# Softmax attention: the second query projection and the output-weight split moved behind transposes and split of the probabilities

## What was changed

On TensorE the second query projection of the next unit is issued behind the transposes of pair 3, not ahead of them. On ScalarE the high parts of pairs 0 and 1 come ahead of the copy of the output weights, and that of pair 3 comes ahead of the squares of the first query tile and the copy of the second. On VectorE the low part of the output weights is made behind the low parts of all four pairs.

```diff
@@ TensorE
                     query(0, n + 1)
                 pe.wait_ge(done["pT"], 4 * n + 1)
                 probs_T(2, n)
-                if front:
-                    query(1, n + 1)
                 pe.wait_ge(done["pT"], 4 * n + 2)
                 probs_T(3, n)
+                if front:
+                    query(1, n + 1)
                 if front:
                     pe.wait_ge(done["kv"], n + 2)
                 values(0, n, odd)
@@ ScalarE
                 exps(3, n, first)
                 if front:
                     kv_part("kv_ctx", 1, n + 1, 1 - odd)
+                probsT_hi(0, n)
+                probsT_hi(1, n)
                 if pos == "start":
                     weights_hi("wo", g + 1)
-                probsT_hi(0, n)
-                probsT_hi(1, n)
                 if prep:
                     ctx_hi(n + 2)
                 if front:
                     copy_q(n + 1, 0)
                 probsT_hi(2, n)
+                probsT_hi(3, n)
                 if front:
                     square_q(n + 1, 0)
                     copy_q(n + 1, 1)
-                probsT_hi(3, n)
@@ VectorE
-                if pos == "start":
-                    weight_lo("wo", 4 * g + 4)
                 probsT_lo(0, n)
                 if front:
                     ctx_rows(n + 1)
                 probsT_lo(1, n)
                 probsT_lo(2, n)
                 probsT_lo(3, n)
+                if pos == "start":
+                    weight_lo("wo", 4 * g + 4)
```

More of the change, by code:

```diff
@@ L1328, in turn @@
                 probs_T(2, n)
+                pe.wait_ge(done["pT"], 4 * n + 2)
+                probs_T(3, n)
                 if front:
                     query(1, n + 1)
-                pe.wait_ge(done["pT"], 4 * n + 2)
-                probs_T(3, n)
                 if front:
```

## The computation

```python
q = rms_norm((x @ wq).reshape(B, L, 16, 128), q_norm_w)
k = rms_norm((x @ wk).reshape(B, L, 4, 128), k_norm_w)
v = (x @ wv).reshape(B, L, 4, 128)
k_ctx = rms_norm((ctx @ wk_ctx).reshape(B, T, 4, 128), k_norm_w)
v_ctx = (ctx @ wv_ctx).reshape(B, T, 4, 128)
q, k = rope(q), rope(k)
k_full, v_full = concat([k_ctx, k]), concat([v_ctx, v])   # each repeated for 4 heads
probs = softmax(q @ k_full.T / sqrt(128) + mask)
x = x + (probs @ v_full).reshape(B, L, 2048) @ wo
```

## The kernel as it stood

| what | value |
|---|---|
| median of 3 runs | 1873.45 us (1872.12 to 1877.05) |
| profiled execution, time and span | 1877.31 us, 1875.3 us |
| TensorE busy (matmuls) | 1711.7 us, 91% of the span |
| VectorE busy | 1234.4 us, 66% |
| ScalarE busy | 1040.3 us, 55% |
| GpSimd busy | 843.6 us, 45% |
| mean granted TensorE clock | 0.97 |

### Its profile

One profiled execution on the slowest core, in us unless ns is written; L12 is line 12 of the kernel. 1 busy time (PEld: TensorE's weight loads), 2 busy tenths in 40 slices (PEclk: granted clock), 3 DMA queues, 4 the chain that ended last, 5 costly groups with the idle time before them and its releaser, 6 DMA issues. The chain is left out here.

```text
span 1875.3 us, 30066 instructions
## 1 busy us (share of the span) xinstructions
PE 1711.7 (91%) x10212; PEld 1384.4 (74%) x10244; DVE 1234.4 (66%) x2293; ACT 1040.3 (55%) x2096; POOL 843.6 (45%) x869
## 2 busy tenths in 40 slices
PE   7999999599958999999999999999999999568897
PEld 7999998355537888888888888888888888424443
DVE  4334664399846766667666766766767576469995
ACT  5655444266736655646556565555656555246664
POOL 1111110155437363554636445363644535047876
PEclk9999998799988999999999999999999999889999
DMA  8744675423243222123221232212121220341221
GB/s 306 287 167 167 240 292 213 150 90 106 89 171 125 68 62 73 45 76 128 67 68 46 89 107 76 69 59 76 46 79 57 68 67 23 109 156 51 67 67 40
DMA packets 94211, 203.56 MB, mean 109 GB/s; under 512 B 8352, under 2 KB 42272, under 8 KB 89760
## 3 DMA queue, kind: packets, MB, share of 16 engines
q1 hardware_dynamic: 94112, 202.28, 30.5%
HBM read 157.30 MB, written 44.96 MB: 108 GB/s over the span
## 5 line engine op out<-in xcount | busy, mean ns | idle before, releaser
L1532 POOL TENSOR_TENSOR c_k_sse<-c_k_ss,c_consts 128x2 f32<-128x2 f32 x64 | 12.6, 197 | 464.7 <-DVE c_k_ss L1600 464.6
L1415 ACT ACTIVATE c_probs<-c_A,c_n_bias,c_q_scale 128x384 f32<-128x384 f32 x64 | 42.5, 667 | 153.6 <-DVE c_n_bias L1633 153.6
L1593 DVE TENSOR_TENSOR c_probsT_lo<-c_C,c_probsT_hi 128x768 fp32r<-128x768 f32 x64 | 69.7, 1089 | 74.6 <-ACT c_probsT_hi L1424 74.6
L1644 DVE TENSOR_SCALAR c_probs<-c_probs,c_p_inv 128x384 f32<-128x384 f32 (+1 forms) x256 | 104.6, 451 | 4.6
L63 PE MATMUL c_D<-c_wq_hi,c_xnT_hi 128*128 128x512 f32 x256 | 105.2, 411 | 0.0
L63 PE MATMUL c_A<-c_probsT_hi,c_v_hi 128*128 128x512 f32 x224 | 93.9, 419 | 11.3 <-DVE c_probsT_lo L1593 11.3
L63 PE MATMUL c_D<-c_wq_hi,c_xnT_lo 128*128 128x512 f32 x256 | 100.3, 392 | 0.0
L63 PE MATMUL c_D<-c_wq_lo,c_xnT_hi 128*128 128x512 f32 x256 | 100.0, 391 | 0.0
L1593 DVE TENSOR_TENSOR c_probsT_lo<-c_B,c_probsT_hi 128x768 fp32r<-128x768 f32 x64 | 69.7, 1089 | 37.1 <-ACT c_probsT_hi L1424 37.1
L1593 DVE TENSOR_TENSOR c_oT_lo<-c_A,c_oT_hi 128x512 fp32r<-128x512 f32 x64 | 43.9, 690 | 72.5 <-ACT c_oT_hi L1429 72.5
L63 PE MATMUL c_A<-c_probsT_hi,c_v_lo 128*128 128x512 f32 x224 | 88.8, 397 | 0.0
(11 more groups left out here) (311 smaller groups left out, 6054.2 us busy)
## 6 DMA issues: line engine op xcount, KB each, us to landing
a_ffn_raw<-in_ffn_w SPq DMA_DIRECT2D x8, 3072.0 KB, 17.1
a_ffn_raw<-in_ffn_w SPq DMA_DIRECT2D x8, 2496.0 KB, 10.3
c_raw_xn<-xnT SPq DMA_DIRECT2D x64, 256.0 KB, 3.3
c_raw_ctx<-in_ctxT SPq DMA_DIRECT2D x32, 512.0 KB, 4.9
c_x_res<-xw SPq DMA_DIRECT2D x32, 512.0 KB, 3.7
xw<-c_y SPq DMA_DIRECT2D x32, 512.0 KB, 2.8
ffn_ternary<-a_ffn_out SPq DMA_DIRECT2D x4, 1536.0 KB, 15.2
ffn_ternary<-a_ffn_out SPq DMA_DIRECT2D x4, 1248.0 KB, 8.8
```

What stands on the lines that cost most here:

```text
L1415: ins = act.activation(probs[:, u, j, 0:kb * P], s_area[u][:, j * 512:j * 512 + kb * P], ACT.Exp, bias=n_bias[:, u, j:j + 1], scale=q_scal ...
L1532: pool.tensor_tensor(k_sse[:, i, :], k_ss[:, i, :], k_eps, ALU.add).then_inc(lk["ssek"], 1)
L1593: dve.tensor_tensor(dst_pair[1], ps_ap, f32(dst_pair[0]), ALU.subtract).then_inc(out_sem, 1)
L1644: ins = dve.tensor_scalar(row, row, p_inv[:, u, j:j + 1], None, ALU.mult)
```

## Expected

TensorE was taken as the bound. About 8 us net from steady waits, perhaps 1 us from a switch and 3 us from three starting units summed to 12 to 13 us off 1873.5: 1861 us, between 1852 and 1869.

## Timing with the edit

New time over old: 0.9961, so close to no change.

| kernel | median us | ratio to before, 95% interval |
|---|---|---|
| before | 1874.56 (1871.16 to 1879.95, 12 runs) | 1 |
| changed | 1867.26 (1864.49 to 1870.47, 12 runs) | 0.9961 [0.9949, 0.9973] |

The change takes off 7.3 us.

What follows compares the result with a forecast made beforehand.

Steps and rivals of the forecast that it cites:

- the steady wait: TensorE before the second value product waits for the last low part: 0.37 us a unit, 11.3 us over 31, to go.
- new wait: TensorE's last transposes wait for the second pair's low part: 0.1 us a unit, 3 us in all.
- one switch less: On TensorE, one switch between transposes and matmuls fewer, perhaps 1 us gained.
- The strongest way to the other side: Second query copied 1.5 us later; if GpSimd's second rotation moved as much, rows 1.1 us late, about 20 us net, 1892 us.
- the late context copy: In units starting a weight group, context copy and GpSimd's chain stay about 2 us late against 0.9 us slack; 1.5 us returns.
- The first term: In three units starting a weight group, moving the split removes TensorE's wait for the first low part, about 6 us together.
- The second term: In those three starting units, about 1.5 us each comes back as TensorE's wait for the second query rows.

Runs made afterwards that it cites:

- query part of the change alone: Against the changed kernel, the output weights' split put back to its old place on ScalarE and VectorE; 1864.43 us, ratio to before 0.9955.
- split part of the change alone: Against the changed kernel, TensorE's and ScalarE's old order of pair 3 and the second query restored, output weights' split kept moved; 1878.62 us, ratio to before 1.0025.

## Review

### Why the prediction was right in the sum's direction and wrong in one term

**The main cause of the gain: the steady wait went.** The attention runs 32 units (one sequence and one group of heads each). The forecast was that moving the last transposes ahead of the second query projection removes TensorE's wait of 0.37 us before the second value product in every unit, against a new wait of 0.1 us for the second pair's low part, 8 us net, and 1 us for one switch less. This was right and a little low. A steady unit went from 32.47 to 32.09 us, 10.1 us over 26 such units (an estimate of 12 us for all 31, by 0.38 us each, where 9 were forecast), which is more than the whole measured gain of 7.3 us. The wait's own line (11.3 us, 31 times) vanished. With the query part of the change alone the kernel took 1864.4 us (ratio 0.9955), with the steady unit at the same 32.09 us. The terms, by starts of neighbouring matmuls: before, the last matmul ahead of the wait and the first behind it stand at 962.42 and 963.18, 0.76 us apart where the changed kernel has 0.24 (956.57 to 956.81), and the next step was 0.32 us where it is now 0.22; the new wait costs 0.23 us (1.02 for 0.79). So the old wait was worth 0.6 us and not 0.37, and the new one costs 0.23 us and not 0.1: both were priced too low, and the errors partly cancel. The switch less saves 0.09 us ahead of the first value product (a step of 0.32 us before, 0.23 now), but the last transposes take 0.06 us longer (0.85 for 0.79).

**TensorE's order alone is not enough.** The forecast named ScalarE's order, with the high part made in the time it used to wait for the query, as the reason that nothing moves later. With TensorE's order changed and ScalarE's kept, steady units took 33.20 us, 0.73 us more than before, and the kernel 1897.1 us (ratio 1.0127): ScalarE waited 1.65 us for the query with the finished transposes standing behind it. ScalarE's order alone was not run.

The strongest way to the other side in the forecast, a late second query that delays GpSimd, did not happen: in the changed kernel the rows are done at 962.34 and wanted at 963.26, the 0.9 us of slack of before. The forecast had the query copied out 1.5 us later in the unit and GpSimd's work behind it 0.3 us later; counted from the third pair's transposes, the copy came 1.1 us later and the rows 0.4 us earlier. GpSimd's split of the next input, ahead of that rotation, became shorter (before, then changed):

```profile
963.13 1.66 POOL L1158 TENSOR_TENSOR c_xnT_lo<-c_raw_xn,c_xnT_hi 128x512 fp32r<-128x512 f32 x1
...
957.01 1.31 POOL L1158 TENSOR_TENSOR c_xnT_lo<-c_raw_xn,c_xnT_hi 128x512 fp32r<-128x512 f32 x1
```

Without these 0.35 us the slack would have shrunk by about as much. VectorE's own part of that split began 0.18 us ahead of GpSimd's before and 0.53 us ahead in the changed kernel, which fits the two engines taking turns, as below; no run tested it by itself.

**The step that failed: the three units that start a weight group.** The forecast was that the split of the output weights, moved behind the probabilities, saves the wait for the first low part (about 2 us each), that the late context copy gives 1.5 us of it back as a wait for the second query rows, and that 1 us a unit is left. The first term was right: these waits (1.76, 2.46 and 1.68 us) went, but for 0.23 us in the second unit. The second term failed, at half or two thirds of what came. The three units wait 3.05, 2.31 and 3.05 us for the query rows and take 0.91, 0.46 and 2.50 us more than before, 3.9 us in all where 3 us less was forecast, a difference of 7 us. Of it, 1.55 us is TensorE's half clock behind the third wait (last section); such a stretch follows some of these waits and not others, the old ones included.

With the high copy or the low part left out, and with both, the wait comes apart in the first of these units (one profile of each):

| changed kernel, work left out in the starting units | wait for query rows, us | unit, us |
|---|---|---|
| nothing | 3.05 | 35.35 |
| low part (VectorE) | 1.25 | 33.55 |
| high copy (ScalarE) | 1.44 | 33.73 |
| both | none | 32.10 |

The 1.25 us that stay without the low part are the forecast's late context copy, priced at 1.5 us. The other 1.8 us were not in the sum (the parts do not simply add up: without the high copy 1.44 us stay, as the subtraction then meets another instruction of GpSimd). They come from VectorE's subtraction itself, which in its new place runs beside GpSimd's query rotation. The two rows, VectorE and GpSimd of the changed kernel, show it, with the same instruction of a steady unit as the third:

```profile
855.21 2.88 DVE L1579 TENSOR_TENSOR c_wo_lo<-c_raw_wo,c_wo_hi 128x2048 fp32r<-128x2048 f32 x1
855.91 2.79 POOL L1516 TENSOR_TENSOR c_q_b<-c_q_raw,c_q_sin 128x256 f32<-128x256 f32 x1
...
960.23 0.74 POOL L1516 TENSOR_TENSOR c_q_b<-c_q_raw,c_q_sin 128x256 f32<-128x256 f32 x1
```

GpSimd's instruction takes 2.79 us in place of 0.74 and ends 0.6 us after VectorE's does (858.70 and 858.09), about its own length, so it did its work after the subtraction. With the subtraction left out it took 0.75 us. VectorE's in turn takes 2.88 us in place of 2.29, the instruction that GpSimd was in (until 855.95) ahead of it. In the kernel before, the same subtraction fell into a wait of GpSimd and disturbed nothing:

```profile
855.39 2.29 DVE L1579 TENSOR_TENSOR c_wo_lo<-c_raw_wo,c_wo_hi 128x2048 fp32r<-128x2048 f32 x1
...
857.78 2.37 POOL L1502 TENSOR_TENSOR c_ctxT_lo<-c_raw_ctx,c_ctxT_hi 128x1024 fp32r<-128x1024 f32 x1 [2.00 <-ACT c_ctxT_hi L1369]
```

GpSimd had nothing to do from 855.78 to 857.78, and the subtraction ended at 857.68. The Trainium skill, "SBUF — State Buffer", section "SBUF: two separate sides", says that VectorE and GpSimd share a pair of ports, and that of a VectorE instruction with two SBUF inputs and a GpSimd instruction that reads SBUF the one that starts first holds it for its whole length, while the other is blocked. This trace agrees: the subtraction reads two SBUF tensors, GpSimd's rotation reads SBUF, and one instruction stood until the other had ended (2.79 us beside 0.74).

With the split part of the change alone the kernel was slower, 1878.6 us, ratio 1.0025 [1.0012, 1.0037]. So the measured gain is the query part's 10.1 us in steady units, less what the split part costs in three. How much of the 7.3 us these three took off is known only roughly. The query part alone (0.9955 [0.9940, 0.9970]) and the whole change (0.9961 [0.9949, 0.9973]) overlap. Their traces put the first starting unit at 34.37 and 35.35 us, but the three together only 1.4 us apart, since the query part alone had two stretches of half clock there and the whole change one.

**A term that was not in the sum, and stays open.** Three units (6, 14 and 22) split the query weights of a later group on VectorE, beside GpSimd's rotation of the query rows. In the profile of the kernel before, VectorE's split (2.29 us alone) and the rotation (1.29 us alone) began at nearly the same instant. The rows, unit 6 and then unit 14:

```profile
800.52 2.29 DVE L1579 TENSOR_TENSOR c_wq_lo<-c_raw_wq,c_wq_hi 128x2048 fp32r<-128x2048 f32 x1 [0.24 <-ACT c_wq_hi L1356]
800.53 3.40 POOL L1520 TENSOR_TENSOR c_q_rows<-c_q_a,c_q_b 128x512 f32<-128x512 f32 x1
...
1067.03 1.29 POOL L1520 TENSOR_TENSOR c_q_rows<-c_q_a,c_q_b 128x512 f32<-128x512 f32 x1
1067.06 3.40 DVE L1579 TENSOR_TENSOR c_wq_lo<-c_raw_wq,c_wq_hi 128x2048 fp32r<-128x2048 f32 x1 [0.27 <-ACT c_wq_hi L1356]
```

In units 14 and 22 the rotation began 0.03 us ahead and VectorE stood; TensorE waited 0.28 us for the rows. In unit 6 the split came first, GpSimd stood, TensorE waited 2.41 us, and the unit took 3.96 us longer than in the changed kernel (0.38 of it the steady gain). In the changed kernel the rotation leads by 0.12 us in all three units. The hold-up is in both profiles taken with the old query order and the old place of the last high part (2.41 us of wait each, in unit 6) and in none of those with the new order of TensorE. So it flatters the profiled pair, and some of it may be in the measured 7.3 us as well; how often it comes in executions without a profile stays open.

The measured 1867.3 us lies inside the stated 1852 to 1869, near its upper end. That owes something to luck: the 7 us by which the starting units missed are met in part by a steady gain above the forecast and by whatever unit 6 adds.

### What to carry to other kernels

An operation that is moved off one engine's critical path lands beside something on another engine: before VectorE's two-input SBUF work is moved, look what GpSimd does in the new place, and at the slack of that chain. Where the two begin within a few hundredths of a microsecond, which of them stands can differ from one turn of the loop to the next, as in units 6 and 14 here. Ask also which idle time the old place used for nothing; here the old place lay in GpSimd's own wait. And where a producer is moved earlier on one engine, the consumer's order must follow: the same reorder of TensorE lost 0.73 us a unit with ScalarE's old order and won 0.38 us with its new one.

### What the runs showed of the hardware

TensorE's clock fell behind some of the waits of about 2 to 3 us, and not behind others. The windows view of unit 24 of the changed kernel (the third unit that starts a weight group) shows the stretches behind, across and ahead of its 3.05 us wait (columns: stretch, length, busy us and instructions of PE, PEld, DVE, ACT, POOL, granted clock, DMA share, GB/s):

```profile
1390.40:1394.10 3.70, 3.70 (x12) 3.01 (x13) 0.69 (x1) 0.59 (x1) 1.09 (x2) 0.58 0.25 96
1387.00:1390.40 3.40, 0.35 (x3) 0.03 (x1) 0.69 (x1) 0.00 (x0) 3.32 (x5) 1.00 0.69 206
1384.30:1387.20 2.90, 2.90 (x15) 2.16 (x13) 1.85 (x3) 0.91 (x2) 2.90 (x3) 1.00 0.00 0
```

The clock was full ahead of the gap and mostly at its lower level, 1.2 GHz, for the 3.7 us behind it, which cost 1.55 us (unit 24 is 36.90 us, unit 8, the first starting one, with the same 3.05 us wait 35.35 us). Over the profiles of before, changed, query part alone, split part alone and TensorE's order alone there are 17 waits of 1.67 to 3.05 us in unit 6 and the starting units 8, 16 and 24; 6 of them were followed by such a stretch, among them one behind 1.67 us, and 11 were not, among them one of 3.05 us. None of the six waits of 0.51 to 1.55 us in the kernels with one half of the split left out was. So a wait in this range carries a chance of another 1.1 to 1.6 us, which moves single runs and was no part of the forecast.
